# Four stages of a transformer stack rebuilt as one ordered pipeline over eight batches, with context scores in 32-row tiles

**Trace summary.** How to read it: one execution, slowest core, us unless ns; L and a number is a source line. 1 busy time by engine, 2 the same in 40 slices (tenths; PEclk the granted TensorE clock), 3 DMA queues, 4 the chain that set the end, 5 groups by cost and what they waited for, 6 DMA issues and landing times.

```text
span 645.7 us, 14009 instructions
## 1 busy us (share of the span) xinstructions
PE 573.6 (89%) x5079; PEld 412.6 (64%) x5079; DVE 363.6 (56%) x999; ACT 306.2 (47%) x677; POOL 205.4 (32%) x441
## 2 busy tenths in 40 slices
PE   5698887868999968979999998999999999997996
PEld 4466656546433366656548986788887787785643
DVE  4975956484000078687455574455566443568685
ACT  2363636564444405545104123666666545775532
POOL 7922610013400019010100183444555322358310
PEclk9988998787999988999899997999999999997598
DMA  3400900000212120000705300000000000000000
GB/s 84 135 2 1 195 0 1 0 0 1 63 57 61 48 65 0 2 0 0 193 4 168 95 2 1 2 3 3 3 3 2 2 4 3 2 1 2 1 9 25
DMA packets 25902, 20.04 MB, mean 31 GB/s; under 512 B 3566, under 2 KB 21877, under 8 KB 25845
## 3 DMA queue, kind: packets, MB, share of 16 engines
q1 hardware_dynamic: 23457, 15.66, 8.5%
q0 software_dynamic: 1120, 3.15, 2.4%
q10 hardware_dynamic: 1268, 0.46, 0.3%
HBM read 18.74 MB, written 0.52 MB: 30 GB/s over the span
## 4 chain that ended last, share of the span: by engine, by line
PE 74%; DVE 12%; issue 5%; ACT 5%; POOL 1%; DVEq 1%; ACTq 1%; DMA 0%; POOLq 0%
PE ps L1956 4%; PE ps L1699 4%; PE ps L1785 3%; PE ps L1725 3%; PE ps L1801 3%; PE ps L1840 3%; PE ps L1863 2%; PE ps L1949 2%; PE ps L1855 2%; PE ps L1869 2%; PE ps L1734 2%; PE ps L2013 2%; PE ps L1714 2%; PE ps L1749 2%; PE ps L1874 2%
## 5 line engine op out<-in xcount | busy, mean ns | idle before, releaser
L793 POOL TENSOR_TENSOR guarded<-moments,eps 128x2 f32<-128x2 f32 (+1 forms) x16 | 3.1, 196 | 160.3 <-DVE moments L1269 159.9
L1699 PE MATMUL ps<-keys_bd,q 128*128 x128 | 40.1, 453 | 10.7 <-ACT probs L1032 10.3
L1613 DVE COPY eo<-ps 128x1024 f32 x4 | 4.9, 1225 | 71.2 <-PE ps L1961 71.2
L702 POOL TENSOR_TENSOR rstd<-guarded,minus_half 128x1 f32<-128x1 f32 x72 | 40.6, 563 | 5.7
L1699 PEld LDWEIGHTS ps<-keys_bd,q 128*128 128x128 f32 x128 | 24.2, 202 | 20.8 <-issue 14.9
L809 POOL TENSOR_SCALAR keys_bd<-kT,head_mask 128x308 f32<-128x308 f32 x32 | 34.0, 1083 | 1.2 <-ACT kT L1057 1.2
L1949 PE MATMUL ps<-keys_bd,w1e 128*128 x64 | 29.9, 623 | 1.5 <-ACT vals L1060 1.5
L1956 PE MATMUL ps<-probs,w2e 128*128 128x512 f32 x64 | 28.5, 599 | 1.9 <-ACT probs L1225 1.9
L1427 DVE TENSOR_REDUCE iota_slot<-ps 128x8 f32<-128x1024 f32 x16 | 19.5, 1221 | 17.9 <-PE ps L1822 17.8
L1295 DVE TENSOR_REDUCE negmax<-ps 128x8 f32<-128x616 f32 x32 | 25.4, 794 | 4.7 <-PE ps L1699 4.7
L1439 DVE RECIPROCAL tmp<-ps 128x128 f32<-128x128 f32 x16 | 15.3, 955 | 20.0 <-PE ps L1849 20.0
(11 more groups left out here) (423 smaller groups left out, 1610.2 us busy)
## 6 DMA issues: line engine op xcount, KB each, us to landing
w1e<-in_L_ffn_w SPq DMA_DIRECT2D x8, 256.0 KB, 2.6
w2e<-in_L_ffn_w SPq DMA_DIRECT2D x8, 256.0 KB, 2.9
a_li<-in_L_xattn_a_li_w POOLq DMA_DIRECT2D x6, 256.0 KB, 6.5
w1e<-in_L_ffn_W SPq DMA_DIRECT2D x4, 256.0 KB, 2.8
w2e<-in_L_ffn_W SPq DMA_DIRECT2D x4, 256.0 KB, 3.9
eoT<-in_L_ffn_W SPq DMA_DIRECT2D x4, 256.0 KB, 3.8
vals<-in_L_ffn_W SPq DMA_DIRECT2D x4, 256.0 KB, 4.0
keys_bd<-in_L_ffn_W SPq DMA_DIRECT2D x4, 256.0 KB, 6.7
```

What stands on the lines that cost most here:

```text
L702: pool.tensor_tensor(rstd8[:, b:b + 1], guarded8[:, b:b + 1], minus_half[:, 0:1], ALU.pow)\
L1699: m = pe.matmul(bank(l, g)[:, 0:4 * TC], q[:, l, :], keys_bd[:, NL * i + l, h:h + 4, :], start=True, stop=True)
```

**Old kernel.**

| what | before |
|---|---|
| time, median of 3 runs | 645.88 us (645.5 to 646.54) |
| profiled execution, its own time | 647.9 us |
| its span in the profile | 645.7 us |
| TensorE busy (share of the span) | 573.6 us (89%) |
| TensorE weight load, overlapping | 412.6 us (64%) |
| VectorE, ScalarE, GpSimd busy | 363.6, 306.2, 205.4 us |
| chain that ended last: TensorE / VectorE / issue / ScalarE | 74% / 12% / 5% / 5% |
| gate logits in place (the end of what the change touches) | at 316.9 us |

**Reference program.**

```python
x = x + tanh(g_xattn[0]) * L0_xattn(ln(x), ctx)   # 16 heads of width 8, 77 keys, softmax, output weights
x = x + tanh(g_ffn[0])   * L0_ffn(ln(x))          # soft mixture: 8 experts x 64 slots (SEQ is one batch of 128 here)
x = x + tanh(g_xattn[1]) * L1_xattn(ln(x), ctx)   # as L0_xattn, other weights
x = x + tanh(g_ffn[1])   * L1_ffn(ln(x))          # hard routing: 16 experts, capacity 64
x = x + tanh(g_xattn[2]) * L2_xattn(ln(x), ctx)   # and four more stages behind it

def L0_xattn(q, k):   scores = qh @ kh.T / sqrt(8);  out = softmax(scores) @ vh;  return concat(out) @ Wo + bo
def L0_ffn(x):        xn = rmsnorm(x);  sn = rmsnorm(slot_embeds);  logits = xn @ sn.T
                      dispatch = softmax(logits, over tokens);  combine = softmax(logits, over all slots)
                      slots = dispatch.T @ xn;  h = gelu(slots @ w1 + b1);  eo = h @ w2 + b2;  return combine @ eo
def L1_ffn(x):        score = softmax(x @ Wg + bg);  idx = argmax(score);  ... 16 experts on 64 rows each
```

**Modification.** Everything up to the gate logits becomes one list of (step, batch) for each of four engines, as the later stages have it already. Batches advance one by one through attention 0, the soft mixture, attention 1 and the gate, so steps of different stages and batches stand between each other in each engine's list. The preparations for later stages are put into the same lists. Context scores no longer use the block-diagonal keys: queries are multiplied in four 32-row tiles, against keys masked for one head of each family of four. They are computed twice: once by rows of queries, of which only the maximum is kept (`al`, `am`), and once turned, keys by queries, with the maximum subtracted by a bf16 product (`an`, `ax`), so that the exponential on ScalarE reads them from the accumulators (PSUM) and no transposes of probabilities follow. Sums and values are accumulated in 32-column tiles (`au`, `ao`), and the output is one product (`ap`). The experts of the soft mixture run in two groups of four batches (256 columns), so each weight matrix is loaded twice, into four buffers. The products with the identity ahead of the routing go, those inside the routing stay. The layer norm of the soft mixture and its rms norm become one scaling. Weights of later stages are issued by SyncE in place of GpSimd.

```diff
-            with pe.Fori(0, GROUPS) as i:
-                pe_turn(pe, lambda l: (S["normed"], at(NORMED[n], i, l)), i, lambda l: z[:, l, :],
-                        lambda l: bank(l, 0)[:, 0:P], "zT_psum")
...
-                def scores(hf, l):
-                    for g in (0, 1):
-                        h = 8 * hf + 4 * g
-                        m = pe.matmul(bank(l, g)[:, 0:4 * TC], q[:, l, :], keys_bd[:, NL * i + l, h:h + 4, :],
-                                      start=True, stop=True)
...
-                    m = pe.transpose(bank(l, s_ // 4)[0:T, (s_ % 4) * P:(s_ % 4 + 1) * P],
-                                     probs_of[hf][:, l, s_ * T:(s_ + 1) * T], ident[:, :])
...
-            pe_context_attention(pe, 0)
-            pe_keep_busy(pe, 3, 0)
...
-            pe_late(pe)
...
-                    for c in range(C4):
-                        m = pe.matmul(wide(l, c), w1e[:, l, c * P:(c + 1) * P],
-                                      slotsT[:, 2 * i + l, :, :].rearrange("p b s -> p (b s)"), start=True, stop=True)
...
-            pe_context_attention(pe, 1)
-            pe_keep_busy(pe, 3, 0)
+        P1_PE = order_of(
+            "cx.0 cx.1 kk0.0 kk0.1 vv0.0 vv0.1 at0.0 aq0.0 at0.1 al0.0 aq0.1 at0.2 lv.0 lv.1 al0.1 an0.0 lw.0 at0.3 co.0 "
+            "ax0_0.0 lk.0 an0.1 ax0_1.0 aq0.2 at0.4 ax0_0.1 l2.0 au0.0 ax0_1.1 aq0.3 ao0.0 al0.2 au0.1 ao0.1 al0.3 at0.5 "
...
+            "mc.5 ax0_1.7 msl.4 mct.3 eh.4 mt.6 au0.7 ao0.7 eh.5 ap0.7 et.0 eo.4 md.6 eo.5 msl.5 eh.6 mt.7 eh.7 md.7 "
...
+            "ax1_0.7 gl.4 ap1.6 gt.5 au1.7 ao1.7 gl.5 ap1.7 gt.6 gl.6 gt.7 gl.7")
...
+        def banks_of(stage, b):
+
+            if stage == "eh":
+                return (0, 1) if b % 2 == 0 else (2, 3)
+            if stage[:2] in ("al", "ax"):
+                return (0, 1, 2, 3)
...
+            for stage, b in P1_PE:
+                s, n = b % 2, int(stage[2:3]) if stage[2:3] in ("0", "1") else 0
+                vacated(pe, stage, b)
...
+                elif stage in ("al0", "al1"):
+                    ready(pe, "aqe" + stage[2], b)
+                    ready(pe, ("kd" if b // 4 else "ka") + stage[2], 0)
+                    for c in range(C4):
+                        for j in range(4):
+                            m = pe.matmul(ps[:, j, c * TC:(c + 1) * TC], xa_q[rows_of(j), s, :], kmask[n][rows_of(j), b, c, :],
+                                          start=True, stop=True)
...
+                elif stage[:2] == "ax":
+                    h = int(stage[-1])
+                    ready(pe, "ane" + stage[2], b)
+                    for c in (0, 1):
+                        for j in range(4):
+                            pe.matmul(ps[0:TC, j, chunk(c)], pick[rows_of(j), 2 * h + c, 0:TC], xa_partsT[rows_of(j), s, :],
+                                      start=True, stop=False)
+                        for j in range(4):
+                            m = pe.matmul(ps[0:TC, j, chunk(c)], kmask[n][rows_of(j), b, 2 * h + c, :], xa_q[rows_of(j), s, :],
+                                          start=False, stop=True)
+                elif stage in ("au0", "au1"):
...
+                    for c in range(C4):
+                        for j in range(4):
+                            m = pe.matmul(ps[rows_of(j), BANK["R"], 0:P], mask_c[0:TC, c, 0:DM],
+                                          xa_p[0:TC, s, c // 2, chunk(2 * j + c % 2)], start=(c == 0), stop=(c == C4 - 1))
...
+                elif stage in ("ap0", "ap1"):
+                    ready(pe, "aw" + stage[2], b)
+                    m = pe.matmul(psum("M")[:, 0:P], xa_mix[:, s, :], wo16[:, n, :], start=True, stop=True)
...
+                elif stage == "eh":
+                    ready_all(pe, "mse", range(b // EX0 * PER, b // EX0 * PER + PER))
+                    pe.wait_ge(loaded_w1[b % NW0], 16 * (b // NW0 + 1))
+                    for c in range(C4):
+                        m = pe.matmul(ps[:, 2 * s + c // 2, c % 2 * 256:c % 2 * 256 + 256], w1_of[b % NW0][:, chunk(c)],
+                                      slotsT[b // EX0][:, b % EX0, :, :].rearrange("p b s -> p (b s)"), start=True, stop=True)
...
+                elif stage in ("am0", "am1"):
+                    ready(dve, "al" + n, b)
+                    freed(dve, "ag" + n, b)
+                    end(dve.tensor_reduce(xa_neg[:, s, :].rearrange("p (j i) -> p j i", j=4),
+                                          ps[:, 0:4, 0:4 * TC].rearrange("p j (c t) -> p j c t", t=TC), AX.X, ALU.max, negate=True))
...
+                elif stage[:2] == "ae":
+                    h = int(stage[-1])
+                    ready(act, f"ax{n}_{h}", b)
...
+                    end(act.activation(xa_p[0:TC, s, h, :].rearrange("p (j m) -> p j m", j=4), ps[0:TC, 0:4, 0:2 * P], ACT.Exp,
+                                       scale=SC16))
```

More of the change, by code:

```diff
@@ L30 @@
 B = 8
[L31 to L34, removed]
+NL = 4
+GROUPS = 2
+PER = B // GROUPS
 TC = 77
@@ L44 @@
 NSLOT = EX1 * CAP
+NW0 = 4
 LN_EPS = 1e-5
@@ L113, in build_program @@
         gates_in = sb("gates_in", [P, 8])
[L114 to L118, removed]
         col_at, n_col = {}, 0
+        bo = sb("bo", [P, 2, P])
         for name in VECTORS:
@@ L142, in build_program @@
         family = sb("family", [P, 4])
[L143 to L149, removed]
+        masked = sb("masked", [P, 2, C4, P])
+        kT = sb("kT", [P, 4 * P])
+        bd_flat = front[:, :]
+        keys_of = lambda ap: ap.rearrange("p (b c t) -> p b c t", b=B, c=C4)
+        slotsT = [ap.rearrange("p (e b s) -> p e b s", e=EX0, b=PER) for ap in (bd_flat[:, 0:2048], bd_flat[:, 6560:8608])]
+        combineT = bd_flat[:, 2464:6560].rearrange("p (b c n) -> p b c n", b=B, c=4)
         slot_of = bd_flat[:, 0:8192].rearrange("p (c n) -> p c n", c=8)
@@ L173, in build_program @@
         slot_id = sb("slot_id", [P, 8])
[L175 to L182, removed]
+        w2x = {("a2", "k"): sb("a2_wk", [CW, HID]), ("a2", "v"): sb("a2_wv", [CW, HID])}
+        blocks_w = sb("blocks_w", [P, 10 * HID])
+        for n, key in enumerate([("a1", "q"), ("a1", "k"), ("a1", "v"), ("a1", "li1"), ("a1", "li2"), ("a1", "li3"),
+                                 ("a2", "q"), ("a2", "li1"), ("a2", "li2"), ("a2", "li3")]):
+            tile = blocks_w[:, n * HID:(n + 1) * HID]
+            w2x[key] = tile.rearrange("p (c n) -> p c n", c=C4) if key[1] in ("li1", "li3") else tile
         affine = sb("affine", [P, 5, P])
@@ L351, in build_program @@
[L351 to L370, removed]
+        ]}
+        P1_PE = order_of(
[16 rows of a table added]
+        P1_ACT = order_of(
[11 rows of a table added]
+        P1_DVE = order_of(
[14 rows of a table added]
+        P1_POOL = order_of(
[5 rows of a table added]
         L2_PE = order_of(
@@ L487, in build_program @@
                     held = max([("zT1e", b), ("yT1e", b)], key=PLACE.get) if stage == "zT1" else (EMPTIES[stage], b)
-        EARLY_CONSTS, CONSTS, FIRST_CONSTS, VEC_ROWS_CLEAR = 14, 22, 11, 12
-        BLOCK_CONSTS = 28
+        P1_ON, P1_PLACE = {}, {}
+        for engine, order in (("pe", P1_PE), ("act", P1_ACT), ("dve", P1_DVE), ("pool", P1_POOL)):
+            for n, key in enumerate(order):
+                P1_ON[key], P1_PLACE[key] = engine, n + 1
+        P1_ENDS = {"pe": len(P1_PE), "act": len(P1_ACT), "dve": len(P1_DVE), "pool": len(P1_POOL)}
@@ new lines, in banks_of @@
+        def banks_of(stage, b):
[3 more added lines that the diff above has]
+                return (0, 1, 2, 3)
+            halves = {"cx": "QM", "kk0": "QR", "kk1": "QR", "vv0": "MT", "vv1": "MT", "lx": "MR", "lk": "QT", "lv": "MR",
+                      "lc": "QMR"}
+            if stage in halves:
+                return (BANK[halves[stage][b]],)
+            for region, users in (("T", "at0 at1 an0 an1 mt mct eo gt co l8 l2"), ("Q", "aq0 aq1 md mdt gl lw"),
+                                  ("M", "ao0 ao1 ap0 ap1 msl cb"), ("R", "au0 au1 mc et sn")):
+                if stage in users.split():
+                    return (BANK[region],)
@@ L495, in build_program, with before @@
+        BANK = {"T": 4, "Q": 5, "M": 6, "R": 7}
+        P1_EMPTIED, holder = {}, {}
+        for key in P1_PE:
+            P1_EMPTIED[key] = sorted({holder[n] for n in banks_of(*key) if n in holder})
+            for n in banks_of(*key):
+                holder[n] = emptied_by(*key)
+        def before(stage, b):
+            if b >= 2:
+                return stage, b - 2
+            return (stage[0:2] + "0" + stage[3:], b + B - 2) if stage[2:3] == "1" else None
+        BLOCK_CONSTS = 14
         CONV_LOADS = 16 * 3
-        VEC_LOADS = 16 * (len(VECTORS) + len(ROWS) + 1)
+        VEC_LOADS = 16 * (len(VECTORS) + 3)
@@ L520, in emptied, with ready, ready_all, freed @@
                 after(pe, *EMPTIED[stage, b])
-        def xt(i, lane):
-            return x[:, NL * i + lane, :]
+        def ready(engine, stage, b):
+            engine.wait_ge(S["p1_" + P1_ON[stage, b]], P1_PLACE[stage, b])
```

(125 more changed lines are left out.)

1204 lines of the change are left out of this document (581 added, 623 removed), and 42 rows, old and new, of tables (P1_ACT, P1_DVE, P1_PE, P1_POOL).

**After the run.** Run time went down by 10.6%.

The changed kernel takes 579.66 us (median of 4 runs, 574.23 to 581.92) against 646.21 us for the kernel before in the same comparison: a ratio of 0.894, with a 95% interval of 0.885 to 0.903. The profiled execution is the fastest of the four: 574.23 us, a span of 572.2. Executions more than 1.5% above the fastest of the same kernel count as slow and are left out of the medians and ratios here: three of four with the stages one after another, three of ten with the filled pause. The table sets the two profiles beside each other.

The account below looks back on a forecast made before the run. TensorE was taken to bound the stretch up to the gate logits: work 263 to 228 us, at 95% density plus 14 us, 254 in place of 317. 646 - 63, a little more with full clock: 580 us, range 562 to 602.

Parts of the forecast that it names:

- The work of the new attention: TensorE up to the gate logits: old scores, projections, transposes and values, about 125 us, become about 102 us.
- Some 15 us more from identity products, bias rows and the lower clock, less a few for the experts: TensorE up to the gate logits: some 15 us more saved, experts in two groups costing a few; work 263 to 228.
- The waits: TensorE up to the gate logits, 54 us of waits before: 95% density plus 14 us of start and drain.
- Everything behind the gate logits: Later stages stay as they are, with their 329 us, if the later weights arrive in time.
- The strongest way to end slower: Four shared accumulator banks, held 17 us per batch and layer: stretch over 320 us, whole 655; slower had chance 0.05.

Follow-up runs that it names:

- the filled pause: Three-block order with eleven identity products added in TensorE's list, eight ahead of attention 1's first transpose, three ahead of the first maxima; 639.84 us, 0.991 of the kernel before.
- the kernel that moves one wait: Changed kernel with VectorE's wait for the gate's weights moved from ahead of its whole list to the gate's own step; 582.78 us, 0.902 of the kernel before.

**Why the prediction was right.**

The prediction said 580 us, 562 to 602; the kernel takes 579.66 us against 646.21 before. The main cause: up to the gate logits TensorE sets the pace, and the new lists keep it busy 216 of 245 us where it was busy 263 of 317 us. That TensorE sets the pace is shown by a variant with the score products over all 128 rows in place of four concurrent 32-row tiles: TensorE was busy 93 us longer, the logits came 92 us later, and the kernel took 665.8 us. The new steps need the mixed order: with the same steps sorted into three blocks, so that experts no longer stand between attention steps, the kernel took 637.1 us; with the stages strictly one after another 705.8 us at best.

**The work of the new attention: right in the difference, in part by luck.** The prediction priced the new tiles from like lines of later stages and had the old scores, projections, transposes and values fall from about 125 to about 102 us. The sums of the lines in the profile are 123 and 101 us. (Its own terms add up to 5.85 us per batch and layer where it wrote 6.1, so to 98.5 us; measured are 5.9 without the projection.) But both sums count moments twice. The prediction took the old values at 2 x 15.3 us, while the two groups ran at the same times and kept TensorE busy 15.39 us together; in the new attention the bf16 products and the scores overlap likewise. With each moment counted once, 102 us became 80. The two errors are of one size, so the difference, 22 us, came out as forecast. That the scores are computed twice in more than twice the instructions, and still take less time, hangs on four tiles running at once: as full products these lines take 138 us in place of 43.5.

**Some 15 us more from identity products, bias rows and the lower clock, less a few for the experts: too small.** TensorE's busy time fell by 47 us, 12 more than the prediction's 35, so this term, some 12 net in the prediction, measured 25. Each moment counted once, all lines of the context attention fell from 121 to 92 us (with transposes, queries and bias rows, which are gone), the identity products from 10 to 0, and everything else from 132 to 124 us. The clock is inside these figures: TensorE was busy 47 us at the lower level before and 24 after (the starts without a clock record counted in), which makes some 10 us at 1.13 against 2.00 us for the same 32 tiles, an estimate. The identity products, though, were worth no time: the kernel before without them took 647.05 us against 646.17, since they had stood in waits.

**The waits: right.** The prediction left 26 us of the 54; 29 are left. In the middle of the stretch TensorE is busy 99.8 of 102 us. Since the identity products had filled waits, the waits that went are 34 rather than 25 us and the work that went 39 rather than 47: without these products the kernel before was busy 255 and waited 63 us.

**Everything behind the gate logits: right.** 327.3 us against 328.5; the later weights, now issued by another engine and at other times, arrive in time.

**The strongest way to end slower did not happen.** All scores of a batch share four accumulator banks with reductions and exponentials in the chain, and the prediction asked what would be if each batch and layer held them 17 us. The products, the reduction and the two exponentials of one batch and layer add up to 6.4 us without the handing over (1.24 + 1.67 on TensorE, 1.44 on VectorE, 2 x 1.02 on ScalarE), 102 of the 245 us in all, and the waits for those exponentials are 4.1 us in all. With the three blocks they were 6.8 us.

**What the prediction did not see: the order is worth more than the waits that it removes.** It counted the new order as 28 us of waits. With the three blocks the same 3046 TensorE instructions were busy 251 us in place of 216, most of it because the granted clock fell to 0.50, the lower level of 1.2 GHz, for 82 us in all; the waits grew by 31 us. So about half of what the three blocks lose is busy time, and the mixed list had the upper level as well as fewer waits. With the stages one after another an execution of 722.0 us had 296 us busy and 97 us of waits; the fastest took 705.8 us and was not profiled. The Trainium skill, "TensorE: Matmul & The Clock Gate", section "Loop structure matters more than you think", says that the loop nest decides whether products run at full clock; these traces agree, 216, 251 and, in that slower execution, 296 us for one set of instructions in three orders.

The limits: The separate orders kept, inside each stage, the order made for the mixed list, so another order of separate stages may lose less. The old attention in the new list was not tried, and neither were the experts in two groups, the joined norms or the other engine for the weights by themselves, so the gain is not divided among them. The changed kernel's first 40 us ran at the lower level, with TensorE busy 24 us; whether identity products in its first waits would bring the upper level sooner was not tried (in the kernel before they did, by 10 us, and the end did not move). What exactly brings the clock down stays open: with the 8 us pause ahead of attention 1 filled with identity products the fall came at 231 in place of 222 us, 5 us behind them, among short steps with waits of 0.4 to 1.1 us. One of the three-block order's falls, at 62 to 72 us, is also in the kernel that moves one wait (61 to 71 us) and not in the changed kernel, so a fall at that place does not need the separate blocks.

The executions of the changed kernel spread more than usual, 574.2 to 581.9 us, and the profiled one is the fastest. Its logits at 245 us are 9 us ahead of the 254 that the prediction had, so that the median agrees better with the prediction than this profile does; that it lies within 0.4 us of the 580 is luck, with work 12 us too dear and executions that differ by 8 us. What makes the other executions slower is open: their mean granted clocks, 0.980 at 577.8 us, 0.957 at 581.6 and 0.971 at 581.9 against 0.973 at 574.2, do not follow their times.

**What to carry to other kernels.**

Price a restructured stage by TensorE's lines of like shape that the profile already has, and price concurrent tiles by busy time over count, not by the duration of one; tile by tile that came within 5% here. Before adding lines up, see whether they ran at the same times: two lines of 15.3 us were 15.39 us together, and only the like overlap on the new side kept the difference right. When steps of independent stages are mixed to fill waits, expect the clock to pay a second time: compare the busy time of the same instructions between orders, since here three separate blocks cost 35 us in that alone. Busy time of filler products is not time on the path: ten of them went and nothing moved. And read the clock at a kernel's start from the durations of like products, not from the column alone.

**What the runs showed of the hardware that was not expected.**

- With the second attention in a block of its own, TensorE ran at a granted clock of 0.50 from 222.2 to 266.6 us, busy 31.2 of the 40 us from 226; then came the upper level, to 293.9 us, and 0.50 again for the last 17 us. The same steps mixed with experts had the upper level throughout.
- After 7 us of back-to-back products at the upper level, 5 us of short steps with waits of at most 1.14 us were followed by the lower level: the same 32 tiles took 1.13 and then 2.00 us.
- The clock column showed 1.00 for the first 39.9 us of the changed kernel, of which its trace has no clock record, while the same 32 tiles took 2.00 us there and 1.13 us behind it.
- A full-row product of 77 columns cost 0.23 us and one of 128 columns 0.28 (30.0 and 35.2 us for 128 products each, in attention 1 at the upper level): 40% fewer columns saved 15%.
